# Four split buffers, a reordered channel attention, and the first expert's products directly behind the lists

### What is the reference?

```python
x = x + attn_a(layernorm(x))   # 16 heads of 8, causal, softmax over tokens
x = x + moe(layernorm(x))
x = x + attn_b(layernorm(x))
x = x + moe(layernorm(x))

def attn_b(query, gain, w_q, w_k, w_v, w_o):       # attention between channels
    q, k, v = (heads(mp_linear(query, w, gain)) for w in (w_q, w_k, w_v))
    q, k = mp_normalize(q, axis=(3,)), mp_normalize(k, axis=(3,))
    scores = einsum('bnsh,bnsk->bnhk', q, k / sqrt(S))
    o = einsum('bnhk,bnsk->bnsh', softmax(scores), v)
    return (query * 0.5 + mp_linear(merge(o), w_o, gain) * 0.5) / sqrt(0.5)

def moe(x, Wg, W1, W2, W3):                        # 8 experts, each takes its own top tokens
    scores = (x_flat @ Wg.T).T
    top_vals, token_idx = top_k(scores, 512)       # 4096 tokens / 8 experts
    token_w = softmax(top_vals)
    xg = x_flat[token_idx]
    h = silu(xg @ W1.T) * (xg @ W3.T)              # per expert, 256 hidden
    y = (h @ W2.T) * token_w[..., None]
    return zeros_like(x_flat).at[token_idx].add(y)
```

### Which lines change?

There are four split buffers for queries and four for keys, taken in turn by unit; the third and fourth lie over two of the `probs` buffers, which the projections do not use yet. In the channel attention all statistics stand ahead of the loop over units (the third set of variances stays in its first round); the first batch pair's way through output weights, values and mixer stands behind the loop; a fourth bank of PSUM takes mixed units; the second pair's shares stand ahead of the first new variances; GpSimd normalizes six units, where it took four, and VectorE two. In both expert layers `hidden(0)` stands directly behind the lists, `token_weights(0)` behind it, and the token weights are made one expert ahead, where they were made two ahead.

```diff
--- before.py
+++ after.py
@@ -159,7 +159,6 @@
     owT = sb("owT", [P, D])
     orow = sb("orow", [1, D])
 
-    split = [[sb(f"split{s}{h}", [P, 3, 512], BF16) for h in range(2)] for s in range(2)]
     rest = [[sb(f"rest{s}{h}", [P, 512]) for h in range(2)] for s in range(2)]
     V = sb("V", [P, NG, KB, HG * DH])
     VW = 48
@@ -197,6 +196,12 @@
         if len(shape) == 1:
             return part
         return part.rearrange(f"p ({' '.join(names)}) -> p {' '.join(names)}", **dict(zip(names, shape)))
+
+
+    NSP = 4
+    split = [[sb(f"split{s}{i}", [P, 3, 512], BF16) if i < 2 else over_a(("p2", "p3")[s], [3, 512], BF16)
+              for i in range(NSP)] for s in range(2)]
+    taken["p2"] = taken["p3"] = 0
 
 
     num = [over_a("AO", [512]) for c in range(2)]
@@ -304,7 +309,7 @@
     xn_ok, xt_ps, xt_sb = sem("xn_ok"), sem("xt_ps"), sem("xt_sb")
     qk_ps, v_ps, hi_ok, rest_ok, mid_ok, lo_ok, v_sb = (sem(n) for n in (
         "qk_ps", "v_ps", "hi_ok", "rest_ok", "mid_ok", "lo_ok", "v_sb"))
-    stored = [sem("stored0"), sem("stored1")]
+    stored = [sem(f"stored{i}") for i in range(NSP)]
     pads_ok = sem("pads_ok")
     qk_in, m_in = [sem(f"qk_in{i}") for i in range(NQ)], [sem(f"m_in{c}") for c in range(2)]
     ring_full, ring_free = sem("ring_full"), sem("ring_free")
@@ -379,8 +384,8 @@
         "sq_ok", "ss_ok", "sds_ok", "qkn_ok", "cs_ps", "cm_ok", "ce_ok", "ca_ok", "m1_ps", "m1_ok", "c_ps",
         "cp_ok", "bo_ps", "b_ok"))
 
-    B_LN, LATE = 4, 4
-    CSB, MIXB, T2B = (6, 1), (2, 3, 4), (0, 5)
+    B_LN, LATE = 4, 6
+    CSB, MIXB, T2B = (6, 1), (2, 3, 4, 6), (0, 5)
 
     OUT_W = 2
 
@@ -412,7 +417,7 @@
                 for s in range(2):
                     sp.wait_ge(lo_ok, 2 * u + s + 1)
                     sp.dma_start(qk_dram[s][b, :, :, 512 * h:512 * h + 512].rearrange("t p n -> p t n"),
-                                 split[s][h][:]).then_inc(stored[h], 16)
+                                 split[s][u % NSP][:]).then_inc(stored[u % NSP], 16)
 
             def load_qk(g, halves=(0, 1)):
 
@@ -463,13 +468,13 @@
             for u in range(2 * B):
                 store_parts(u)
                 if u == 2:
-                    for h in range(2):
-                        sp.wait_ge(stored[h], 32)
+                    for i in range(2):
+                        sp.wait_ge(stored[i], 32)
                     sp.wait_ge(pads_ok, 1)
                 if u in (2, 3):
                     load_qk(0, (u - 2,))
-            for h in range(2):
-                sp.wait_ge(stored[h], 32 * B)
+            for i in range(NSP):
+                sp.wait_ge(stored[i], 32 * (2 * B // NSP))
             sp.wait_ge(pads_ok, NQ)
             load_qk(1)
             load_m(0, 0)
@@ -759,7 +764,7 @@
 
             experts(0)
             for u in range(2 * B):
-                gp.wait_ge(ln_ok, B_LN + (1 if u == 0 else 2 if u < 4 else 3))
+                gp.wait_ge(ln_ok, B_LN + (1 if u < 2 else 2 if u < 4 else 3))
                 reached(gp, bt_ps, u - 1)
                 centre_and_scale(u % 2, 4 * u).then_inc(bx_ok, 1)
 
@@ -861,10 +866,10 @@
                 for s in range(2):
                     dve.wait_ge(hi_ok, 2 * u + s + 1)
                     dve.scalar_tensor_tensor(rest[s][h][:], ps[:, 2 + 2 * s + h, :], bias[:, s:s + 1],
-                                             split[s][h][:, 0, :], ALU.add, ALU.subtract).then_inc(rest_ok, 1)
+                                             split[s][u % NSP][:, 0, :], ALU.add, ALU.subtract).then_inc(rest_ok, 1)
                 for s in range(2):
                     dve.wait_ge(mid_ok, 2 * u + s + 1)
-                    dve.tensor_tensor(split[s][h][:, 2, :], rest[s][h][:], split[s][h][:, 1, :],
+                    dve.tensor_tensor(split[s][u % NSP][:, 2, :], rest[s][h][:], split[s][u % NSP][:, 1, :],
                                       ALU.subtract).then_inc(lo_ok, 1)
                 if u == OUT_W:
                     output_weights()
@@ -1087,19 +1092,18 @@
                 link(dve.reciprocal(rz[:], ps[:, 6, 1:2]))
                 link(dve.tensor_scalar(wtok[:], ew[:], rz[:], None, ALU.mult))
                 weights_of(0)
-                weights_of(1)
-                weights(0)
-                weights(1)
                 for e in range(E):
                     if e + FIRST < E:
                         rows_of(e + FIRST)
-                    if e + 2 < E:
-                        weights_of(e + 2)
+                    if e + 1 < E:
+                        weights_of(e + 1)
                     gate(e)
+                    if e == 0:
+                        weights(0)
                     if e + FIRST < E:
                         indices(e + FIRST)
-                    if e + 2 < E:
-                        weights(e + 2)
+                    if e + 1 < E:
+                        weights(e + 1)
 
             experts(0)
 
@@ -1158,30 +1162,29 @@
 
             STATS = 3 * B
             stats_of_unit(0)
-            variances(B_LN, STATS + 1, 0, 4)
-            for u in range(1, 4):
+            stats_of_unit(1)
+            variances(B_LN, STATS + 2, 0, 8)
+            stats_of_unit(2)
+            stats_of_unit(3)
+            variances(B_LN + 1, STATS + 4, 8, 16)
+            for u in range(4, 2 * B):
                 stats_of_unit(u)
-            variances(B_LN + 1, STATS + 4, 4, 16)
             for s in range(2 * B):
                 sums(s)
-                if s < 2:
-                    stats_of_unit(4 + 2 * s)
-                    stats_of_unit(5 + 2 * s)
                 if s == 5:
                     row_maximum(0)
                 if s == 6:
                     shares(0)
-                if s == 7:
-                    mixer(0)
                 scaled_keys(s)
-                if s == 1:
+                if s == 0:
                     variances(B_LN + 2, STATS + 8, 16, NB)
 
+            mixer(0)
             row_maximum(1)
             add_mixed(0)
             add_mixed(1)
+            shares(1)
             new_variances(0)
-            shares(1)
             add_mixed(2)
             add_mixed(3)
             mixer(1)
@@ -1190,10 +1193,9 @@
                 add_mixed(2 * b)
                 add_mixed(2 * b + 1)
                 new_variances(b)
-                dve.wait_ge(ln_ok, B_LN + 4 + b)
-                if b == 2:
-                    dve.wait_ge(fs[1].x_ok, fs[1].x_ok_0 + LATE)
-                normalize(1, (2 * b, 2 * b + 1))
+            dve.wait_ge(ln_ok, B_LN + 7)
+            dve.wait_ge(fs[1].x_ok, fs[1].x_ok_0 + LATE)
+            normalize(1, range(LATE, 2 * B))
 
             experts(1)
 
@@ -1212,18 +1214,18 @@
 
             def parts(b, h):
 
-                reached(act, stored[h], b * 32)
                 u = 2 * b + h
+                reached(act, stored[u % NSP], 32 * (u // NSP))
                 for s in range(2):
                     act.wait_ge(qk_ps, 2 * u + s + 1)
-                    act.activation(split[s][h][:, 0, :], ps[:, 2 + 2 * s + h, :], ACT.Identity,
+                    act.activation(split[s][u % NSP][:, 0, :], ps[:, 2 + 2 * s + h, :], ACT.Identity,
                                    bias=bias[:, s:s + 1]).then_inc(hi_ok, 1)
                 act.wait_ge(v_ps, u + 1)
                 act.activation(V[:, 4 * b:4 * b + 4, 4 * h:4 * h + 4, :].rearrange("p g n c -> p n g c"),
                                ps[:, 6 + h, :].rearrange("p (n g c) -> p n g c", n=4, g=4), ACT.Copy).then_inc(v_sb, 1)
                 for s in range(2):
                     act.wait_ge(rest_ok, 2 * u + s + 1)
-                    act.activation(split[s][h][:, 1, :], rest[s][h][:], ACT.Copy).then_inc(mid_ok, 1)
+                    act.activation(split[s][u % NSP][:, 1, :], rest[s][h][:], ACT.Copy).then_inc(mid_ok, 1)
 
             act.wait_ge(bias_sb, 1)
             xt_copy(0)
@@ -1335,27 +1337,26 @@
                 act.activation(m1[:, 2 * g:2 * g + 2, :], ps[:, CSB[g], 0:2 * P].rearrange("p (b n) -> p b n", b=2),
                                ACT.Copy, scale=0.5 ** 0.5).then_inc(m1_ok, 1)
 
-            deviations(B_LN, 0, 4)
+            deviations(B_LN, 0, 8)
             keep_turned(0)
-            deviations(B_LN + 1, 4, 16)
+            deviations(B_LN + 1, 8, 16)
             for s in range(2 * B):
                 if s + 1 < 2 * B:
                     keep_turned(s + 1)
                 queries_and_squares(s)
                 norms(s)
-                if s == 1:
+                if s == 0:
                     deviations(B_LN + 2, 16, NB)
                 if s == 5:
                     exponentials(0)
-                if s == 6:
-                    through_output(0)
+            through_output(0)
 
             def new_deviations(b):
                 deviations(B_LN + 3 + b, KB * b, KB * b + KB)
 
             exponentials(1)
+            through_output(1)
             new_deviations(0)
-            through_output(1)
             turned(1, (0,))
             new_deviations(1)
```

(31 more changed lines are left out.)

### Where does the old version spend its time?

One profiled execution on the slowest core, in us unless ns is written; L12 is line 12 of the kernel. 1 busy time (PEld: TensorE's weight loads), 2 busy tenths in 40 slices (PEclk: granted clock), 3 DMA queues, 4 the chain that ended last, 5 costly groups with the idle time before them and its releaser, 6 DMA issues. The chain is left out here.

```text
span 979.9 us, 16314 instructions
## 1 busy us (share of the span) xinstructions
PE 697.7 (71%) x5714; PEld 384.7 (39%) x5714; DVE 676.9 (69%) x1937; ACT 430.5 (44%) x656; POOL 359.4 (37%) x536
## 2 busy tenths in 40 slices
PE   5878999988999799988976335887337570268860
PEld 3534443443443443434315223554126560146540
DVE  6797999989999799979905776552037568855420
ACT  3624777766777477766772210323124420012220
POOL 6743222232222222222221005587633120066875
PEclk9957999989999799989988556999769795579996
DMA  4631011120112201120006541243330060013432
GB/s 124 205 102 34 32 42 43 60 71 29 46 45 73 66 29 42 58 75 28 13 12 188 179 153 33 63 74 69 30 89 1 0 204 1 0 44 64 88 53 23
DMA packets 64721, 63.29 MB, mean 65 GB/s; under 512 B 7290, under 2 KB 53380, under 8 KB 64644
## 3 DMA queue, kind: packets, MB, share of 16 engines
q1 hardware_dynamic: 53380, 53.89, 17.5%
q0 software_dynamic: 11264, 8.40, 6.5%
HBM read 35.40 MB, written 26.48 MB: 63 GB/s over the span
## 5 line engine op out<-in xcount | busy, mean ns | idle before, releaser
L877 DVE TENSOR_REDUCE blockmax<-ps 128x4 f32<-128x512 f32 x576 | 359.4, 683 | 45.9 <-PE ps L1438 25.8
L1251 ACT ACTIVATE probs<-ps 128x1024 f32<-128x1024 f32 (+3 forms) x384 | 292.0, 809 | 146.2 <-PE ps L1468 139.7
L1432 PE MATMUL ps<-ka,qa 48*128 48x256 bf16 (+3 forms) x960 | 202.9, 307 | 19.3 <-DVE blockmax L877 10.6
L569 POOL TENSOR_SCALAR_AFFINE_SELECT probs<-probs 128x512 f32<-128x512 f32 x128 | 81.0, 634 | 278.5 <-ACT probs L1251 277.6
L1484 PE MATMUL ps<-probs,vaug 128*32 128x512 f32 (+3 forms) x1536 | 169.4, 513 | 13.4 <-issue 7.5
L1468 PE MATMUL ps<-qa,ka 51*128 51x512 bf16 (+3 forms) x768 | 151.5, 337 | 2.2 <-ACT probs L1251 1.5
L740 POOL DMA_INDIRECT probs<-xn_dram,idx x64 | 62.0, 968 | 152.8 <-issue 84.5
L1468 PEld LDWEIGHTS ps<-qa,ka 51*128 51x128 bf16 x768 | 47.1, 94 | 136.7 <-ACT probs L1251 108.0
L1436 PE MATMUL ps<-halves_cut,halves_id 64*128 64x128 bf16 x512 | 99.6, 228 | 0.0
L1432 PEld LDWEIGHTS ps<-ka,qa 48*128 48x128 bf16 x960 | 82.4, 97 | 40.4 <-DVE blockmax L877 31.9
L1438 PE MATMUL ps<-halves_cut,halves_id 64*128 64x64 bf16 x512 | 88.3, 196 | 0.0
(11 more groups left out here) (252 smaller groups left out, 1036.2 us busy)
## 6 DMA issues: line engine op xcount, KB each, us to landing
o_dram<-osum SPq DMA_DIRECT2D x16, 256.0 KB, 2.0
xn_dram<-probs SPq DMA_DIRECT2D x16, 256.0 KB, 2.6
q_dram<-split SPq DMA_DIRECT2D x8, 384.0 KB, 2.7
k_dram<-split SPq DMA_DIRECT2D x8, 384.0 KB, 3.2
qa<-q_dram SPq DMA_DIRECT2D x32, 96.0 KB
ka<-k_dram SPq DMA_DIRECT2D x32, 96.0 KB
V<-wp_dram SPq DMA_DIRECT2D x8, 384.0 KB, 3.2
AO<-wp_dram SPq DMA_DIRECT2D x8, 384.0 KB, 3.3
```

Source lines behind the costliest of these rows:

```text
L569: return gp.affine_select(out=out, in_=out, pattern=pattern, base=base, channel_multiplier=mult, compare_op=op, fill=fill)
L877: dve.tensor_reduce(blockmax[c][:, maxima_at(c, n):maxima_at(c, n) + 4], bank.rearrange("p (k c) -> p k c", k=4), AX.X, ALU.max).then_inc( ...
L1251: act.activation(probs[t % NP][:, 2 * pr:2 * pr + 2, off:512], ps[:, 2 * pr:2 * pr + 2, off:512], ACT.Exp, scale=SCALE).then_inc(exp_ok, 1)
L1432: ins = pe.matmul(bank[:, at * P:(at + k) * P], qa[par][mine, jp, qb * P:(qb + 1) * P], ka[par][mine, jp, kb * P:(kb + k) * P], start=True ...
```

### How long did it take before?

| what | value |
|---|---|
| time, median of 3 runs (lowest to highest) | 985.16 us (980.73 to 988.68) |
| profiled execution: time, span | 981.92 us, 979.9 us |
| busy share of the span: PE, DVE, ACT, POOL | 71%, 69%, 44%, 37% |
| granted TensorE clock, mean of the span | 0.862 |

### Faster or slower?

Run time went down by 2.5%.

The changed kernel takes 960.05 us (median, 953.85 to 966.07) against 982.94 us (980.01 to 988.68) for the kernel before in the same runs: a ratio of 0.9746, 95% interval 0.9699 to 0.9793. The profiled execution took 953.85 us, its span is 952.1 us where that of the kernel before was 979.9.

The account below looks back on a forecast made before the run. The prediction took the expert stage as a queue on GpSimd, and ScalarE's store waits as holding up the projections. From 985.2 us it took 6 (projections), 6 (channel attention) and 10 (experts): 963 us, between 954 and 973.

Parts of the forecast that it names:

- Experts: Both expert layers: first expert starts 10 us earlier, 5 us kept of GpSimd's 7.92 us idling; two layers 10 us.
- Channel attention: Channel attention: statistics and first batch pair's product leave the loop, about 5 us; with mixer and normalization terms net 6 us.
- the mixer behind the loop: Channel attention: the first mixer now follows the loop over units, which costs 1 to 2 us back.
- the mixing behind: Channel attention, behind the first mixer: VectorE loses the normalization of two units to GpSimd, 2.15 us.
- Projections: Projections: four split buffers remove ScalarE's waits for stores, 3.34 and 4.04 us; 6 of 7.4 us kept.
- The way to a slower kernel: Experts: picking and token-weight product join each expert's cycle, passing GpSimd by 2 us, near 1005 us; slower by over 1% 0.03.

### Why was the prediction right on the time and wrong in two of its terms?

The main cause of the gain is the order in the expert layers. GpSimd gathers each expert's rows and scatters the results in one queue, which bounds these layers, and its idle time ahead of the first scatter fell from 7.92 to 0.54 us in the first layer; from the first gather to the first scatter it took 20.66 and 20.83 us where it took 28.02 and 28.08. That is 14.6 us of the 22.9 us between the medians (982.94 and 960.05). With the new expert order alone the kernel fell to 970.41 us from 985.93, a ratio of 0.9878.

**Experts, forecast 5 us per layer, measured 7.4 and 7.3.** The prediction had the first expert's products start 10 us earlier, because the two token-weight products no longer stand ahead of them, and counted on half of that as gain. The mechanism was right, the size too small. Measured from the first gather, the first expert's transposes start 10.4 us earlier (7.1 instead of 17.5 us behind it), as forecast. The step that failed is the part that the low clock and the remaining token-weight product would take back: 5 us were allowed for it, and 3.0 us were taken back. TensorE began the first expert's products at the low clock (1.91 us for a pair that takes 1.02 at full clock), but it then worked on without a break: over the 4 us up to 600 us of the span it was busy throughout at a granted clock of 0.51, over the 4 us behind at 1.00, and the token-weight product that stands there took 1.89 us, not 3.75. With the token weights made one expert ahead but still in front of the first expert, only 4.9 and 3.3 us were won, so putting the first expert in front is worth a good part of the gain. The gain has now met its next bound: sixteen gathers fill GpSimd until 0.54 us before the first scatter, where 0.30 us lie between one gather and the next.

**Channel attention, forecast 6 us, measured 2.7.** The step that failed is that taking the statistics and the output-weight product out of the loop over the eight units would win about 5 us: 2.3 us were won. Ahead of the loop 1.4 us were won (first statistics to first sums, 15.27 to 13.90). In the loop the named costs did vanish: the first two rounds fell from 11.95 to 10.55 us, and the last from 7.37 to 4.40. But the four rounds between rose from 19.19 to 22.67 us, which gave 3.5 us back. The other two parts came about as forecast: the mixer behind the loop cost 1.9 us (last sums to first addition, 6.33 to 8.26; forecast 1 to 2), and the mixing behind won 2.4 us (31.44 to 29.08; forecast 2.15).

What gave the 3.5 us back are two rounds of 6.72 and 6.71 us, each followed by a shorter one. They came again, to 0.02 us, with the channel attention alone changed. They do not come from the variances that stand in the first round: with those ahead of the loop the first round fell to 3.86 us and rounds of 6.71 us stayed. In the two of them TensorE waits 1.88 and 2.25 us for the scaled keys, the mean granted clock is 0.75, and the next projection takes 2.70 and 2.64 us instead of 1.89. With extra products in TensorE's waits one such round ran at 1.00 and took 5.05 us, and so did one of the loop as it was before, in the kernel with the token weights still in front. There a round of 5.05 us and its short neighbour of 3.80 took together what two even rounds of before took, 8.85 us. Two rounds of 5.05 us in place of 6.72 and 6.71 would take 3.3 us off; by this estimate the low clock is nearly all of the 3.5 us. That the clock makes a long round longer is shown; why the rounds pair up, and what brings the clock down in some of them, stays open.

The Trainium skill, "TensorE: Matmul & The Clock Gate", section "HAM oscillation — how this bites in real kernels", describes waits that bring the clock down anew in every tile, so that each tile starts cold. The two long rounds agree with that only in part, as the round between them ran at 1.00. The length of the wait alone does not decide it here: that round of 5.05 us in the loop as it was before ran at 1.00 with a wait of 2.25 us in it.

**Projections, forecast 6 us, measured 5.1.** The two waits for stores, 3.34 and 4.04 us, vanished, and with the split buffers alone the first score product started at 49.89 us instead of 55.16. The prediction allowed 1.4 us for loads that have to land; instead 2.2 of the 7.4 us came back as new waits of ScalarE in unit 5, 1.61 us for VectorE and 0.39 and 0.23 for TensorE. It also named units 5 and 7: by the timeline the waits stood ahead of units 5 and 6, and with four buffers a unit rewrites the buffer of four units earlier, not two.

**The way to a slower kernel did not come about.** The fear was that token weights made only one expert ahead would join each expert's cycle and pass GpSimd. They did not lengthen it where it counts: from the first scatter to the last it took 85.39 and 85.12 us before, 85.31 and 85.12 after.

So 22 us were forecast and 22.4 us are found in the three stages, yet two terms missed: the experts gave 4.6 us more and the channel attention 3.3 us less, and the sum agreed because they cancel. That it came so close is luck.

### What carries over to other kernels?

Where one engine's queue of transfers bounds a stage, the idle time ahead of its first dependent item can be worth nearly its full length (here 7.4 of 7.9 us), up to the engine's own work in that time; move what that item doesn't need behind it on every engine that feeds it. Price the work that moves at the clock that it will meet in its new place: the same product took 3.75 us behind waits, at a clock of 0.50, and 1.89 us at 1.00, behind products that ran without a break. In a loop whose engines wait for each other, what is won in one round can be lost in the others, here to the clock, so forecast the new rhythm and its clock round by round, and not the removed pieces alone.

### What was not expected of the hardware?

A loop whose code was untouched changed its length from profile to profile. With the split buffers alone the loop over units took 38.45 us from the first sums to the last, as before (38.51), but with the token weights in front 39.83 and with the expert order alone 41.50 us. In the last, a small instruction of VectorE in the scaling of the keys took 1.11 us beside GpSimd's normalization where it took 0.23 before; TensorE then waited 2.02 us for the scaled keys where it had waited 1.14, the clock fell, and the next round took 6.72 us at 0.75 where it took 4.46 at 1.00. That the other engine's work held VectorE up is read from the times alone: in all eight profiles each of the two small instructions there that took over 0.3 us ran while GpSimd was normalizing. And extra products that nothing reads made a stage shorter: with them the channel attention took 84.71 us, and 88.86 without.
